# Two attention layers, a quantized feed-forward and a 16-expert mixture on eight cores: the expert stage in another order

### What is the reference?

```python
router_logits = x @ gate_w.T
biased = router_logits + expert_bias
_, sel = lax.top_k(biased, TOP_K)                       # 4 of 16 experts
raw = jnp.take_along_axis(router_logits, sel, axis=-1)
rw = jax.nn.softmax(raw.astype(jnp.float32), axis=-1).astype(x.dtype)
g = jnp.zeros((T, E), x.dtype).at[jnp.arange(T)[:, None], sel].add(rw)
routed = jnp.zeros_like(x)
for e in range(E):
    routed = routed + g[:, e:e + 1] * _swiglu(x, w1[e], w2[e], w3[e])
shared = _swiglu(x, sw1, sw2, sw3)                      # silu(x w1) * (x w3), then w2
out = shared + routed
```

### What does the change do?

The gate and up products of experts 7 to 16 are given to the steps 0, 1, 2, 4, 6, 8, 10, 12, 13 and 15 (before, the last was at step 12). In steps 1 to 15 the spread of the gates stands before the gate and up products instead of behind them. A down product runs three steps behind instead of two. Of the low parts, VectorE makes those of experts 15 and 16 instead of 14 and 16. In the head, expert 0's products with the high part of x stand before the router's first products, and the `make_product` of experts 2 and 3, with the silu of expert 2, stand earlier among the router's operations.

```diff
-            AHEAD, LEAD_END = 7, 4
+            AHEAD, DOWN_LAG = 7, 3
+            GATE_UP_STEPS = (0, 1, 2, 4, 6, 8, 10, 12, 13, 15)
...
-            BY_DVE = (EN - 3, EN - 1)
+            BY_DVE = (EN - 2, EN - 1)
...
-            gate_ups_at, made = [], AHEAD
-            for j in range(EN):
-                upto = min(EN, j + 1 + max(LEAD_END, AHEAD - j // 2))
-                gate_ups_at.append(range(made, max(made, upto)))
-                made = max(made, upto)
+            gate_ups_at = [[AHEAD + GATE_UP_STEPS.index(j)] if j in GATE_UP_STEPS else [] for j in range(EN)]
...
                         warm(WARM_HEAD, idle)
+                        first_highs()
                         route(0)
-                        first_highs()
                         route(1)
                         first_lows()
...
                         for j in range(EN):
-                            for n in gate_ups_at[j]:
-                                gate_up(n)
+                            if j in (0, SHARED):
+                                for n in gate_ups_at[j]:
+                                    gate_up(n)
                             if j != SHARED:
                                 spread_gates(j)
-                            if j >= 2:
-                                down_mm(j - 2)
-                        for j in (EN - 2, EN - 1):
+                            if 0 < j < SHARED:
+                                for n in gate_ups_at[j]:
+                                    gate_up(n)
+                            if j >= DOWN_LAG:
+                                down_mm(j - DOWN_LAG)
+                        for j in range(EN - DOWN_LAG, EN):
                             down_mm(j)
...
-                        for j in range(2):
+                        for j in range(3):
                             make_silu(j)
...
-                        for j in range(2, AHEAD):
+                        for j in range(3, AHEAD):
                             make_silu(j)
...
                         make_product(1)
+                        make_product(2)
...
                         link(nc.vector.tensor_tensor(EX[:, :, :], SI[:, :, :], EX[:, :, :], ALU.mult))
+                        make_product(3)
                         link(nc.vector.tensor_reduce(CNT[:, :], EX[:, :, :], AX.X, ALU.add))
                         link(nc.vector.reciprocal(CNT[:, :], CNT[:, :]))
-                        make_product(2)
...
-                        for j in range(3, AHEAD):
+                        for j in range(4, AHEAD):
                             make_product(j)
```

### Where does the old version spend its time?

One profiled execution on the slowest core, in us unless ns is written; L12 is line 12 of the kernel. 1 busy time (PEld: TensorE's weight loads), 2 busy tenths in 40 slices (PEclk: granted clock), 3 DMA queues, 4 the chain that ended last, 5 costly groups with the idle time before them and its releaser, 6 DMA issues. The chain is left out here.

```text
span 319.8 us, 6721 instructions; the slowest of 8 cores (316.3 to 319.8 us)
## 1 busy us (share of the span) xinstructions
PE 271.1 (85%) x2308; PEld 153.0 (48%) x2308; DVE 240.1 (75%) x571; ACT 190.3 (60%) x397; POOL 145.1 (45%) x195
## 2 busy tenths in 40 slices
PE   5697599999999999999998829764789898989994
PEld 5364265656546555564654525321663357433331
DVE  1896878989989998898996964799659336765463
ACT  1273467776787777678675536996120874354542
POOL 8366464880898628933041311654320002017552
PEclk9799789999999999999997985999599999999999
DMA  6947417427375343523301000000003000000000
GB/s 156 282 124 187 134 36 236 120 70 202 98 239 129 100 134 123 171 85 101 99 4 52 3 0 0 0 1 1 2 1 99 3 2 0 2 0 0 2 2 33
DMA packets 24420, 24.26 MB, mean 76 GB/s; under 512 B 3665, under 2 KB 22418, under 8 KB 24002
## 3 DMA queue, kind: packets, MB, share of 16 engines
q1 hardware_dynamic: 23280, 19.62, 22.0%
q0 software_dynamic: 528, 3.34, 2.8%
q10 hardware_dynamic: 578, 0.86, 1.0%
HBM read 16.33 MB, written 7.34 MB: 74 GB/s over the span
## 5 line engine op out<-in xcount | busy, mean ns | idle before, releaser
L822 DVE TENSOR_REDUCE M<-PS 128x8 f32<-128x1024 f32 x72 | 87.4, 1219 | 8.3 <-PE PS L532 6.3
L711 ACT ACTIVATE PT<-PS 128x512 f32<-128x512 f32 x144 | 82.5, 602 | 15.3 <-PE PS L551 14.5
L551 PE MATMUL PS<-QDW,KPB 97*128 97x512 f16 x144 | 55.4, 394 | 2.8 <-DMA QDW<-MT 2.2
L575 PE MATMUL PS<-PT,VR 128*25 128x128 f32 x1152 | 40.4, 283 | 0.0
L575 PEld LDWEIGHTS PS<-PT,VR 128*25 128x25 f32 x1152 | 29.9, 106 | 7.6 <-issue 4.0
L532 PE MATMUL PS<-KD,HL 32*128 32x512 f16 x144 | 28.7, 390 | 5.3 <-DVE KD L801 3.5
L1446 POOL TENSOR_TENSOR HLE<-HE,HH 128x512 f16<-128x512 f32 x15 | 17.3, 1154 | 29.0 <-ACT HH L1558 28.9
L982 PE MATMUL PS<-onesf 128*128 128x128 f32 x164 | 28.4, 323 | 2.0 <-DVE onesf L970 1.1
L722 ACT COPY OT<-PS 128x256 f32<-128x256 f32 x36 | 13.4, 373 | 25.1 <-PE PS L575 25.1
L409 POOL TENSOR_TENSOR NWT<-MV,CONST 128x4 f32<-128x4 f32 x14 | 2.8, 200 | 55.3 <-DVE MV L784 27.9
L982 PEld LDWEIGHTS PS<-onesf 128*128 128x128 f32 x164 | 24.8, 230 | 4.5 <-issue 3.3
(11 more groups left out here) (222 smaller groups left out, 592.7 us busy)
## 6 DMA issues: line engine op xcount, KB each, us to landing
k_scratch<-HL SPq DMA_DIRECT2D x27, 128.0 KB, 2.7
KPB<-k_scratch SPq DMA_DIRECT2D x9, 384.0 KB
q_scratch<-HL SPq DMA_DIRECT2D x27, 128.0 KB, 3.0
QDW<-q_scratch SPq DMA_DIRECT2D x36, 96.0 KB
w_raw<-in_w POOLq DMA_DIRECT2D x3, 1024.0 KB, 6.4
CX<-in_ctxT SPq DMA_DIRECT2D x9, 256.0 KB, 3.6
X<-in_x SPq DMA_DIRECT2D x8, 256.0 KB, 6.4
packed<-in_packed ACTq DMA_DIRECT2D x1, 581.0 KB
```

Source lines behind the costliest of these rows:

```text
L551: nc.tensor.matmul(bank[2 + g % 2], KP[u][0:MROW + 1, g, tok], QD[u][0:MROW + 1, g, :, tok], start=first, stop=True).then_inc(st_mm, 1)
L575: ins = nc.tensor.matmul(bank[4][32 * c:32 * c + VS, half * S:(half + 1) * S], values[:, start:start + VS], PT[:, b % 2, n // HG, n % HG * ...
L711: nc.scalar.activation(PT[:, b % 2, g, :], bank[2 + g % 2], ACT.Exp, scale=SCALE).then_inc(exped, 1)
L822: nc.vector.tensor_reduce(M[:, b % 2, 2 * HG * half:2 * HG * (half + 1)], PS[:, at:at + 1024].rearrange("p (h t) -> p h t", t=S), AX.X, AL ...
```

### What were the times without the change?

| what | value |
|---|---|
| median of 3 runs | 321.6 us (321.28 to 321.72) |
| time of the profiled execution; its span on the slowest core | 321.57 us; 319.8 us |
| expert stage in the trace | about 270 to 319.8 us |
| busy over the span: PE, DVE, ACT, POOL | 271.1, 240.1, 190.3, 145.1 us |
| busy in 270 to 320 us: PE, DVE, ACT, POOL | 42.98, 28.02, 22.54, 17.31 us |
| `make_product`, `gate` on VectorE, mean | 685, 684 ns |
| silu, `make_hi` on ScalarE, mean | 594, 618 ns |
| `make_low`: GpSimd; VectorE (expert 14; the shared expert) | 1154 ns; 686 ns; 1229 ns |
| router's gates turned by TensorE at | 282.50 us |
| last gate and up product; last matmul; copy of the output begin at | 306.72; 316.25; 316.67 us |

### What did the forecast say?

TensorE's instruction order and its holes were taken to set the end; holes of 3.55 us close, small 0.1 us gaps stand against a 0.2 us new hole, so about 3.6 us saved: 318.0 us, between 317.2 and 319.6.

### Faster or slower?

Run time went down by 1.2%.

| | before | after |
|---|---|---|
| median (lowest to highest) | 321.44 us (321.10 to 321.72), 4 runs | 318.05 us (316.11 to 319.21), 4 runs |
| profiled execution; span of its slowest core | 321.57 us; 319.8 us | 317.61 us; 315.8 us |
| expert stage, on the eight cores | 49.37 to 49.48 us | 45.00 to 45.06 us |

The ratio is 0.988, with a 95% interval from 0.9833 to 0.9927: 2.3 to 5.4 us less. It runs from the start of the last transposition of x on TensorE, which is the same instruction in every kernel here, to the end of the core's span. What lies ahead of that point is the same program before and after, and it scatters by several microseconds from core to core; the stage behind it agrees among the eight cores of one execution within 0.05 to 0.21 us, so a change of some tenths in its mean can be read from a single profile.

What follows compares the result with a forecast made beforehand.

Steps and rivals of the forecast that it cites:

- All six waits: TensorE's holes from 284 us and in the head: 0.42, 0.65, 0.80, 0.62, 0.60 and 0.46, summing to 3.55 us.
- the two holes that it named there: Head on TensorE: 0.42 us before the router products and 0.65 us at 279.16, waiting for expert 2's product, both close.
- the other four: Loop on TensorE: 0.80 us at 287.36 and the last three holes, 1.68 us, all close.
- the gates, coming later, cost nothing: Head: gates come one product (0.69 us) later, but TensorE turns them about 2.6 us after they were made.
- the last three holes: Tail: 1.68 us of waits for low parts after gate-up products ran out by 308 us; step 15 and lag three close them.
- every low part then has over 3 us: Tail: with the last pair at step 15 and three experts of lag, each low part has over 3 us.
- the hole of 0.80 us ahead of expert 0's down product: At 287.36 us, waiting for expert 0's low part; three gate-up pairs and four spreads now stand before it, so it goes.
- a new hole: Ahead of expert 6's up product on TensorE: about 0.2 us may open because the gates come later.
- small gaps: Smaller gaps of 0.1 us that also close, set against the 0.2 us of new hole.
- A fall of TensorE's granted clock under the denser stretch: Rival, TensorE's last 30 us: denser packing halves the clock for an 8 us slice, costing about 4 us: 322.0 us.
- Half of the tail's holes staying open: Rival, tail: GpSimd and VectorE leave half the tail's holes open, giving 319 us.

Runs made afterwards that it cites:

- the loop's part alone: Kernel before with the changed loop, steps, lag and low parts, head as before: 319.1 us, ratio 0.9915 (0.9883 to 0.9947), stage mean 46.34 us.

### Why was the prediction right, and which term was too small?

**The cause: TensorE's holes, and nothing else.** The prediction said that TensorE sets the end of the expert stage by its order of instructions, that its products stay the same, and that the time saved is that of the holes closed. That is what happened. From the last transposition of x to the end, the stage fell from 49.43 to 45.04 us, 4.39 us, on each of the eight cores alike. All six waits that the trace of before shows on TensorE there, 0.42 to 0.80 us of idle time each, are gone, and the same products run without a break at a granted clock of 1.00.

**Not GpSimd.** The chain of waits before led over GpSimd's low parts. GpSimd made the same 15 of them in the same 17.3 us after, and its idle time in front of them only fell from 29.0 to 23.1 us. An engine that waits for 29 us beside 17 us of work is a link with latency, not a limit of throughput; what helped was other TensorE work put over that latency, and an earlier start of the chain that ends in GpSimd.

**Head and loop.** The prediction took the holes one by one, as things that add. With the head's part alone (expert 0's products with the high part of x ahead of the router's, VectorE's products of experts 2 and 3 earlier) the stage fell by 1.31 us and exactly the two holes that it named there closed (no run parts the two edits); with the loop's part alone it fell by 3.08 us and exactly the other four closed. The sum, 4.39 us, is the whole. Its guess that the gates, coming later, cost nothing held too: TensorE waited nowhere for them. Their delay was much smaller than the one product of 0.69 us that it reckoned with: from the last transposition to the gates VectorE took 9.36 us before (279.50 + 0.22 - 270.36) and 9.43 us after (280.01 + 0.22 - 270.80). The slack ahead of TensorE's turning of the gates was 2.78 us before, not 2.6.

**The tail.** The prediction laid the last three holes to the gate and up products' being used up and said that the last pair of gate and up products at step 15 *and* down products three experts behind (a lag of three) close them. Its working that every low part then has over 3 us held: the shortest time, expert 15's, is 3.56 us (spread at 307.65, down product at 311.21 us). But it did not see that, with the spreads early, either alone does most of it. With the lag put back to two alone the stage lost 0.41 us, with the gate and up products at the old steps alone 0.59 us, with each step's spread behind its products again 0.34 us; with lag and steps both put back 2.01 us, and the hole of 0.80 us ahead of expert 0's down product, which stayed closed in each single case, opened again. No run has the lag of three or the late products without the early spreads. Why lag and late products stand in for each other can be read from rows: from the spread of an expert's gates to the end of its low part on GpSimd it takes 3.15 us (before, expert 12: spread at 308.11, down product started by its low part at 311.26 us). A TensorE step without gate and up products is 1.07 us long, one with them 2.36 us. With a lag of two, two bare steps and the next spread give 2 x 1.07 + 0.32 = 2.46 us, 0.7 us too little; one step with products among them gives 3.75 us, and so does a third bare step, nearly: 3.53 us. Either is enough for one expert. Neither alone serves the very end, where the low parts of the last experts come one behind the other and the down products only 0.65 us apart: most of the 0.3 to 0.6 us that each single undoing cost was lost there, ahead of the down products of experts 14 to 16.

**The term that was too small.** The prediction summed the idle times in the brackets, 3.55 us, took off 0.2 us for a new hole, added a little for small gaps, and came to 3.6 us. The stage gained 4.39 us. What was too small is the size of the holes themselves. The brackets count from the end of the matmul in front, and the profile's page says that this end is modelled: the rows give a matmul of 512 columns 0.38 us, but undisturbed ones start 0.215 us apart. From start to start, the hole of 0.65 us ahead of expert 4's up product is larger: the matmul before it started at 278.13 and it at 279.16 us, 1.03 us apart, where 0.215 us is usual, so 0.81 us. Here is the row in front of it, from the timeline of before:

```profile
278.13 0.38 PE L1452 MATMUL PS<-XHR,experts_lo 128*128 128x512 f16 x1
```

Counted in this way (with 0.315 us where a spread and a product follow each other) the head's start, the five other holes, and one without a bracket ahead of 312.45 us come to 0.52 + 0.81 + 0.87 + 0.70 + 0.13 + 0.78 + 0.63 = 4.44 us. The feared new hole ahead of expert 6's up product measures 0.04 us after the change (280.64 to 280.89 us, less 0.215). That leaves 4.40 us, beside the measured 4.39. The Trainium skill bears on both numbers. Its page Perfetto Trace Analysis, section Per-engine timelines, calls the end that the profiler reports for a TensorE instruction an estimate, computed from the instruction's size and a delay of SBUF. Its page TensorE: Matmul & The Clock Gate, section "Wait — 56ns, not 53.3ns?", gives 215.7 ns from start to start for back-to-back matmuls of 512 columns at 2.4 GHz. The rows here agree with that: 0.215 us.

**The time itself.** 318.05 us came out where 318.0 was forecast, closer than the reasoning deserves: the median fell by 3.39 us, less than the 4.39 us of the stage. So a saving put 0.8 us too low met a median that showed 1.0 us less than the stage gained: luck. Where the 1.0 us went is shown for one pair of executions only: in the profiled ones the slowest core began the stage at 270.36 us before and 270.80 us after, and the time fell by 3.96 us, which is 4.39 less that delay. The rest is taken for scatter ahead of the stage: averaged over the eight cores the stage began no later after (268.1 us) than before (268.6 us), and 19 runs of the kernel before, taken beside the experiments, lie between 320.00 and 324.45 us. The ratio's interval, 2.3 to 5.4 us less, holds 4.39.

**The rivals.** A fall of TensorE's granted clock under the denser stretch did not come: it was 1.00 from 280 us to the last matmul, its level of 2.4 GHz, as before. Half of the tail's holes staying open did not come either; but the room is small: the low part of the shared expert ends at 310.89 + 0.69 = 311.58 us, and its down product starts at 311.86 us, 0.28 us later; for expert 15 the room is 0.41 us (310.80 to 311.21 us), for expert 14 0.90 us (309.67 to 310.57 us). The shorter lag used up the first two, the spreads put behind again that of expert 15, and the old steps that of expert 14.

### What carries over to other kernels?

When the chain of waits runs over an engine that is idle most of the time, look at the busiest engine's holes instead, and set the distance between producing and consuming steps so that the lag times the *shortest* step covers the latency of the chain between them, here 3.15 us against two or three steps of 1.07 us and the spread of 0.32 us in front of the down product. Where the rows of matmuls overlap, as here, size a hole on TensorE from start to start of matmuls, not from the idle time printed in front of one. And where the rest of a program scatters by microseconds, measure the stage that was changed, from a fixed instruction to the end, on all cores.

### What did the runs show of the hardware?

VectorE's subtraction of two tiles in SBUF took 0.68 to 0.69 us alone and 1.23 us when GpSimd was in the middle of its own, for 0.68 us of that time; so it was on all eight cores. GpSimd's took 1.16 us all the same. Timeline of before, the two last low parts:

```profile
313.95 1.16 POOL L1446 TENSOR_TENSOR HLE<-HE,HH 128x512 f16<-128x512 f32 x1 [1.55 <-ACT HH L1558]
314.42 1.23 DVE L1446 TENSOR_TENSOR HLE<-HU,HH 128x512 f16<-128x512 f32 x1 [0.60 <-ACT HH L1558]
```

After, the same instruction on VectorE starts at 310.89 us, 1.2 us behind GpSimd's last one (308.51 + 1.16 us), and takes 0.69 us; so giving VectorE the last two low parts in a row, with GpSimd done, also took 0.54 us off the last. A short overlap cost little: with the gate and up products at the old steps VectorE's low part of expert 15 ran beside the last 0.17 us of GpSimd's and took 0.72 us. VectorE's gate products, which read one tile from SBUF and one from PSUM, took 0.68 to 0.69 us whether GpSimd worked or not.

The eight cores run the same program up to the stage and still take different times to reach it, each counted from its own first instruction: within one execution, with the lag put back to two, between 261.86 and 272.49 us. The stage itself then took 45.40 to 45.56 us on all of them.
